# The loads of the attention stacks: an outer dimension of 32 or 16 rows in place of 2, from q and k stored with high and low part side by side

**Profile.** The page is one execution under the profiler, slowest core; times in us unless marked ns, Lnnn a source line. Parts: engine busy times, 40 slices in busy tenths (PEclk is TensorE's granted clock), DMA queues, the critical chain, the costliest instruction groups (busy, mean ns, idle before and its releaser), DMA issues.

```text
span 1979.8 us, 34359 instructions
## 1 busy us (share of the span) xinstructions
PE 1774.2 (90%) x11023; PEld 984.6 (50%) x11024; DVE 674.6 (34%) x1544; ACT 1176.7 (59%) x1444; POOL 422.9 (21%) x248
## 2 busy tenths in 40 slices
PE   6927899999999999999999999999987999999960
PEld 5722222222222222222222368888876788878850
DVE  6641222222222222222222343444362333333326
ACT  2217799999999999999999843233221222222210
POOL 5215000000000000000000041111147965455016
PEclk9968899999999999999999999999998999999985
DMA  5966412212112122122121120000003222222014
GB/s 138 326 154 209 112 42 60 52 45 58 49 50 54 46 57 52 43 60 49 49 57 46 45 75 12 11 11 11 11 1 138 98 90 98 77 90 87 27 41 147
DMA packets 140132, 142.38 MB, mean 72 GB/s; under 512 B 76961, under 2 KB 115233, under 8 KB 136097
## 3 DMA queue, kind: packets, MB, share of 16 engines
q1 hardware_dynamic: 121600, 102.20, 18.9%
q0 software_dynamic: 10416, 36.71, 5.4%
q10 hardware_dynamic: 8080, 3.03, 0.9%
HBM read 99.50 MB, written 42.40 MB: 72 GB/s over the span
## 4 chain that ended last, share of the span: by engine, by line
PE 77%; SPq 5%; DMA 4%; POOL 4%; DVE 3%; ACT 3%; issue 3%; ACTq 1%; DVEq 0%; POOLq 0%
PE psum L1437 23%; PE psum L1421 19%; PE psum L1524 17%; PE psum L1535 9%; PE psum L1544 3%; ACT probs L860 2%; SPq L494 2%; DMA x_stage<-sorted_x_d 2%; POOL y_rows L783 2%; POOL sorted_x_d L757 2%; PE psum L1484 1%; PE psum L1450 1%; ACTq L843 1%; PE psum L1343 1%; DMA v_stack<-v_d 1%
## 5 line engine op out<-in xcount | busy, mean ns | idle before, releaser
L860 ACT ACTIVATE probs<-psum 128x1024 f32<-128x1024 f32 x1024 | 947.4, 1104 | 85.6 <-DVE psum L1079 75.7
L1437 PE MATMUL psum<-probs,v_stack 128*32 128x512 f32 x4096 | 550.8, 610 | 0.7 <-ACT probs L860 0.5
L1421 PE MATMUL psum<-q_stack,k_stack 64*128 64x512 f32 x2048 | 460.4, 493 | 50.5 <-DMA q_stack<-shift_d 28.9
L1421 PEld LDWEIGHTS psum<-q_stack,k_stack 64*128 64x128 f32 x2048 | 187.2, 185 | 582.8 <-ACT probs L860 520.1
L1079 DVE TENSOR_TENSOR psum<-psum,band 128x256 f32<-128x256 f32 (+3 forms) x608 | 217.5, 359 | 686.5 <-PE psum L1421 676.1
L1524 PE MATMUL psum<-w_parts,xt_hi 128*128 (+1 forms) x1088 | 351.6, 404 | 8.7 <-issue 4.9
L885 ACT ACTIVATE hidden<-psum 128x512 f32<-128x512 f32 x136 | 81.4, 598 | 323.0 <-PE psum L1524 323.0
L1524 PEld LDWEIGHTS psum<-w_parts,xt_hi 128*128 128x128 f32 x1088 | 202.2, 190 | 61.3 <-issue 17.0
L724 POOL TENSOR_TENSOR x_res<-x_res,bo_row 128x1024 f32<-128x1024 f32 x8 | 19.2, 2399 | 924.7 <-DMA x_res<-in_L_attn_hidden_states 924.7
L1524 PE MATMUL psum<-w_parts,xt_lo 128*128 (+1 forms) x544 | 216.6, 398 | 0.0
L1535 PE MATMUL psum<-w_parts,ht_hi 128*128 (+1 forms) x1088 | 205.8, 290 | 6.9 <-issue 3.6
(11 more groups left out here) (179 smaller groups left out, 1051.6 us busy)
## 6 DMA issues: line engine op xcount, KB each, us to landing
w_raw<-in_L_ffn_W POOLq DMA_DIRECT2D x24, 1024.0 KB, 7.9
k_stack<-k_d SPq DMA_DIRECT2D x64, 256.0 KB
q_stack<-q_d SPq DMA_DIRECT2D x64, 128.0 KB
k_stack<-k_d SPq DMA_DIRECT2D x64, 128.0 KB
k_stack<-far_d SPq DMA_DIRECT2D x64, 112.0 KB
sorted_x_d<-zeros SPq DMA_DIRECT2D x1, 5120.0 KB, 17.3
x_stage<-sorted_x_d SPq DMA_DIRECT2D x37, 128.0 KB, 2.0
sorted_y_d<-y_sb SPq DMA_DIRECT2D x36, 128.0 KB, 1.7
```

Source lines behind the costliest of these rows:

```text
L860: nc.scalar.activation(probs[:, at:at + 2, :], score_buf[BUF[n]], ACT.Exp).then_inc(exp_done, 1)
L1421: last = mm(buf[:, slot, :], k_stack[par][group, kc * P:(kc + 1) * P], q_stack[par][group, at:at + BLK], start=True, stop=True)
L1437: last = mm(p_acc[VCOLS * qb:VCOLS * (qb + 1), :], v_stack[b][:, kc, :], probs[:, c % RING * QB + 2 * half + slot, :], start=kc == 0, stop ...
```

**Starting point.**

| | before |
|---|---|
| time, median of 3 | 1981.31 us |
| profiled execution, its own time | 1981.49 us |
| its span | 1979.8 us |
| TensorE matmul busy | 1774.2 us (90%) |
| ScalarE busy | 1176.7 us (59%) |
| VectorE busy | 674.6 us (34%) |
| DMA queue of SyncE | 121600 packets, 102.20 MB, 18.9% of 16 engines |
| mean granted clock of TensorE | 0.955 |

**Computes.**

```python
x = L0_attn_hidden_states                      # (2, 2048, 256)
# attention: 16 heads of 16, rel_bias in 32 buckets (max distance 64)
q, k, v = shape(x @ Wq + bq), shape(x @ Wk + bk), shape(x @ Wv + bv)
scores = jnp.einsum('bhqd,bhkd->bhqk', q * 0.25, k) + position_bias * 8.0
attn = softmax(scores)
x = _layernorm(x + (attn @ v, heads side by side) @ Wo + bo)
# one shared expert and 8 routed ones (argmax of x @ Wg), each geglu 256 -> 1024 -> 256
x = _layernorm(x + geglu(x, shared) + geglu(x, expert of its token))
```

**Change tried.** In DRAM, q_d and k_d become (row, part, token) in place of (part, row, token), q with the low part first and k with the high part first. The load of 32 partitions of a stack reads rows of both parts with one merged outer dimension of 32 rows. Before, it had an outer dimension of 2 parts by 16 rows, and q's was a broadcast of the high part. So q's 32 partitions now hold low and high part of each row, k's hold high and low; the 16 other partitions hold the product of the two high parts. The products that a score sums are the same three. Number and sizes of the loads per unit stay as they were; their order within a group changes.

```diff
-    q_d, k_d = (scratch(n, (2, EMBD, TOKENS), FP32) for n in ("q_d", "k_d"))
+    q_d, k_d = (scratch(n, (EMBD, 2, TOKENS), FP32) for n in ("q_d", "k_d"))
...
-                both, low, far = slice(r0, r0 + 2 * HEAD_DIM), slice(r0 + 2 * HEAD_DIM, r0 + 3 * HEAD_DIM), slice(r0 + FAR_ROW, r0 + GROUP)
-                engine.dma_start(q_stack[b][both, :].bitcast(FP32),
-                                 q_d[0, rows, queries].unsqueeze(0).to_broadcast([2, HEAD_DIM, Q_COLS])).then_inc(loaded, 16)
-                engine.dma_start(k_stack[b][both, :].bitcast(FP32), k_d[:, rows, keys]).then_inc(loaded, 16)
-                engine.dma_start(q_stack[b][low, :].bitcast(FP32), q_d[1, rows, queries]).then_inc(loaded, 16)
-                engine.dma_start(k_stack[b][low, :].bitcast(FP32), k_d[0, rows, keys]).then_inc(loaded, 16)
+                both, high, far = slice(r0, r0 + 2 * HEAD_DIM), slice(r0 + 2 * HEAD_DIM, r0 + 3 * HEAD_DIM), slice(r0 + FAR_ROW, r0 + GROUP)
+                for stack, src, cols, high_part in ((q_stack[b], q_d, queries, 1), (k_stack[b], k_d, keys, 0)):
+                    engine.dma_start(stack[both, :].bitcast(FP32), src[rows, :, cols].rearrange("d a n -> (d a) n")).then_inc(loaded, 16)
+                    engine.dma_start(stack[high, :].bitcast(FP32), src[rows, high_part, cols]).then_inc(loaded, 16)
...
-                for dst, src in ((q_d[0], q_hi), (q_d[1], q_lo)):
+                for dst, src in ((q_d[:, 1], q_hi), (q_d[:, 0], q_lo)):
...
-                for dst, src in ((k_d[0], k_hi), (k_d[1], k_lo)):
+                for dst, src in ((k_d[:, 0], k_hi), (k_d[:, 1], k_lo)):
```

**Effect.** The kernel now needs 1.6% less time.

The changed kernel takes 1950.64 us, the median of four runs (1947.19 to 1954.18), against 1980.67 us before, where a fourth run has joined the three of the table above: ratio 0.9841, 95% interval [0.9828, 0.9854]. That is 30.0 us less. The profiled execution took 1947.19 us, its span is 1945.4 us.

A forecast was written before the change was run, and what follows sets the result against it. The prediction took TensorE and ScalarE together to bound the kernel. Gains of 14 (first wait) + 10.6 + 7.1 (second, third) + 3 (clock) - 2 (contention) = 33 us gave 1948 us, range 1942 to 1965.

The forecast's parts named there:

- Where it acts: Steady attention, with loads made a unit ahead, gains nothing; the gain lies between 121 and 228 us, where PE waits three times.
- How few engines show in a share: From 121.7 to 147.0 us, a DMA share of 0.32 at 67 GB/s was read as a few engines holding the backlog.
- The cost of the even spread: First wait: about 130 engine-microseconds become 8 us if spread evenly; PE starts at 133.5 instead of 147.38, 14 us gained.
- The second and third pause: PE's waits before the second and third unit, 10.6 and 7.1 us, both go.
- The clock: Sums matmuls run at a low clock after each wait; without two of three pauses some 3 us more are gained.
- The stalled issue: Shift loads' issue stuck 16.91 and 18.79 us behind the backlog of loads whose outer dimension is 2.
- The total: Whole kernel: 33 us gained, 1948 us; faster by over 0.3% was given 0.90.
- the 2 us kept back for contention: 2 us taken off the summed gains for contention.
- The way to the slower side: v's 64-byte pieces are the backlog; spread loads queue behind weights and zeros, some 3 us per wait: 1990 us; slower 0.03.

**Why the prediction came out right, and what in it was off.**

**The main cause.** Before each unit of attention, parts of q and k are loaded into 32 partitions at a time, for TensorE to make scores of. These loads ran on 2 of 16 DMA engines, as their outer dimension was 2, and TensorE waited three times at the start of attention: 18.31, 10.61 and 7.13 us. In the first wait two engines moved 53 GB/s and the others stood idle (share 0.14). With an outer dimension of 32 they run on 16. With the outer dimension of 2 put back alone, the changed kernel takes 1979.04 us, as against 1980.67 before and 1950.64 after. In the old kernel, with each such load cut into two of 16 rows and the old layout kept, the second pause goes, 0.57 us is left of the third, and it takes 1944.80 us. So the layout in DRAM is only a means to a source that can be described as 32 even rows.

**Where it acts: right.** The prediction said that the unit-ahead loads of steady attention gain nothing and that everything is won at the first three units. The load after the second unit is issued 33.1 us sooner, and twelve units later the lead is still 33.1 us.

**How few engines show in a share: right.** It took a share of 0.32 at 67 GB/s, while TensorE stood still, for a few engines with a backlog. The share of 0.14 from 132 to 144 us puts the number at two, and the packet count agrees with 16 afterwards: 1792 more over 128 loads.

**The cost of the even spread: the term that was too small.** It was put at the old packet time divided by 16 engines, 130 / 16 = 8 us, with the first scores at 133.5 us and 14 us gained there. They start at 135.91 us, 11.5 us gained. Sixteen engines are not eight times two: they moved 139 GB/s into these stacks (126 to 128 us) where two had moved 53, so each engine was about three times slower. From 121.7 to 136.0 us the packets took 0.96 x 16 x 14.3 = 220 us of time where 130 were counted. In a steady unit the share rose from 0.20 to 0.36 with 52 GB/s in both. It isn't the layout: the new layout with the outer dimension of 2 has 0.20, and the old one with loads of 16 rows 0.50. v's 64-byte pieces account for a third of the share (0.36 to 0.24 with most of v's loads left out), and for just over 1 us of the first pause (7.26 to 6.00 us).

**The second and third pause: right.** Both went whole (10.6 and 7.1 us), although the zero fill of the experts' buffers still holds the queue for 12.13 us: it is issued 22 us earlier. The third had ended on v's load: with most of v's loads left out of the old kernel it was 2.20 us, and with q's and k's loads spread and v's as they were it is gone. Together with the first, 11.5 + 10.6 + 7.1 = 29.2 us are gone.

**The clock: right in kind, about 4 us in size where 3 were forecast.** The lead of 33.1 less 29.2 us leaves 3.9 us. Between 176 and 200 us the granted clock is 1.00 of 2.4 GHz in place of 0.79. Behind the second and third pause of the old kernel, 22 matmuls took 4.94 and 5.61 us that at the full clock took 3.09, which makes 4.4 us for the two pauses that are gone. The 0.5 us between 3.9 and 4.4 isn't traced.

**The stalled issue: wrong as a cause.** The prediction saw the shift loads' issue, last of a unit's loads, stuck for 16.91 us behind the backlog of the two engines, and counted the landing from it. The backlog alone does not stall it. With most of v's loads left out of the old kernel the backlog stayed, the issue took 1.99 us and TensorE still stood 18.04 us. With v's pieces and the loads spread the issue took 5.65 us, with neither 0.64 us. So the long stall needed both, and it was not what TensorE waited for.

**The total, and the luck in it.** 33 us were forecast, and the traces show 33.1 us at the load after the second unit and 34.4 us between the spans. That the forecast meets 33.1 is partly luck: the first pause gave 2.5 us less than its term and the clock 0.9 us more, and the 2 us kept back for contention were not lost anywhere else. The medians differ by 30.0 us, as the profiled execution (1947.19 us) is the fastest of four. What the slower ones lose, 3 to 7 us, isn't settled, as they have no trace. A kernel with the load written as 4 blocks of 8 rows, which issued the same number of packets, was profiled at 1951.35 us: its experts start at 1121.13 us, 33.4 us sooner than before, and it lost 3.2 us against the changed kernel's 825.3 us from there to the end. So a few us come and go in the experts, which the change does not touch; the cause is open.

**The way to the slower side** (v's pieces as the backlog, loads spread over all engines queueing behind the weights) didn't come: leaving most of v's loads out shortened the first pause of the old kernel by 0.3 us and that of the new by 1.3 us.

**What to carry to other kernels.**

Look at the outer dimension of both sides of each load. Here a 2 kept a load to two engines, and 32 or 16 rows gave it sixteen. A stretch in which an engine waits for loads while the DMA share is low is the sign of it (0.14 here), and a packet count that grows by a few per load at equal bytes shows that more engines take part. Lay data out so that a load is one run of even rows, or cut it into loads of 16 rows. The cut needs no new layout and took 1944.80 us here, though up to the experts it gained 30.3 us where the layout gained 34.4. Expect the gain only where someone waits for the load, and less than the ratio of the engines: from the first load's issue to the first scores, 2 to 16 engines cut 25.6 us (121.80 to 147.38) to 14.4 us (121.54 to 135.91).

Do not take a stalled issue for the wait: leaving out most of v's small pieces ended a stall of 16.91 us, and TensorE started only 1 us sooner after the first load's issue (24.6 us in place of 25.6).

**What the runs showed of the hardware.**

Packets take longer when sixteen engines share the loads of a few partitions. Means over all packets of a size on the SyncE queue from 560 to 620 us of the span, worked out from the trace's packet records (the means mix the loads that the change touches with those of 16 or fewer partitions, which it leaves alone):

```
kernel                                   64 B    8 KB
before (2 engines)                      11 ns   400 ns
after, outer dimension put back to 2    11 ns   395 ns
after (16 engines, 32 partitions)       28 ns   696 ns
before, cut into loads of 16 rows       35 ns   881 ns
```

The median of the 64-byte packets stays at 11 ns in all four, so their means rise by a few long ones.

The Trainium skill, page "SBUF — State Buffer", section "Door 1: The DMA port swizzle", states that four neighbouring partitions share a port and that rows of 32 in a run reach 8 of the 16 ports, so 16 rows reach 4. The direction agrees: 8 KB took 696 ns with 16 engines on loads of 32 partitions, and 881 ns with those loads cut to 16 partitions. No run here held the number of engines while it changed the ports alone, so that this is the cause stays open.

The load with an outer dimension of 32 is also cheaper to issue: a 32-partition load of q took 0.71 us of the SyncE queue in a steady unit before, takes 0.34 us now, and took 0.71 us with the new layout and the outer dimension of 2. Whether the number of dimensions or that of engines does it, no run tells. Nobody waits for it here.
